# Chain rows as fp32 in one row group each, moved from SBUF to SBUF, in place of three bf16 parts through DRAM

**Profiler page.** The page is one execution under the profiler, slowest core; times in us unless marked ns, Lnnn a source line. Parts: engine busy times, 40 slices in busy tenths (PEclk is TensorE's granted clock), DMA queues, the critical chain, the costliest instruction groups (busy, mean ns, idle before and its releaser), DMA issues.

```text
span 2100.5 us, 28484 instructions
## 1 busy us (share of the span) xinstructions
PE 1626.7 (77%) x9380; PEld 822.4 (39%) x9380; DVE 1925.2 (92%) x2932; ACT 1505.6 (72%) x1894; POOL 576.1 (27%) x504
## 2 busy tenths in 40 slices
PE   5788778778877877778777878878778877777764
PEld 3433334443443443334443343444333444343322
DVE  4689999999999999999999999999999999999994
ACT  3777777777777777777777777768678777777650
POOL 4222223232323232223232223233123323132211
PEclk9878999899999899989999989989899999999866
DMA  4777667767766766766776776776777776776760
GB/s 124 180 182 188 172 171 189 184 168 190 187 176 179 187 173 175 186 175 177 187 177 171 186 178 172 188 180 180 178 182 181 186 178 171 176 187 176 184 168 15
DMA packets 109074, 365.76 MB, mean 174 GB/s; under 512 B 10011, under 2 KB 60394, under 8 KB 75776
## 3 DMA queue, kind: packets, MB, share of 16 engines
q1 hardware_dynamic: 105856, 361.84, 67.9%
q0 software_dynamic: 3072, 2.10, 0.6%
HBM read 306.88 MB, written 50.33 MB: 170 GB/s over the span
## 4 chain that ended last, share of the span: by engine, by line
DVE 46%; PE 29%; issue 11%; ACT 7%; DMA 4%; POOL 1%; DVEq 0%; SPq 0%; POOLq 0%; ACTq 0%
DVE g_ps L916 18%; DVE h L930 16%; PE pj L749 8%; PE pj L691 7%; DVE xc L875 6%; PE y_ps L632 5%; PE v_ps L607 5%; ACT dec L454 4%; DMA rt<-ln_rows 3%; DVE dl L885 2%; ACT dec L458 1%; DVE st L848 1%; DMA e<-in_emb,ids_sb 1%; DVE v L968 1%; PE pj L715 1%
## 5 line engine op out<-in xcount | busy, mean ns | idle before, releaser
L930 DVE SCALAR_TENSOR_TENSOR h<-xr,bs,g_ps 128x512 f32<-128x512 f32 x1024 | 720.1, 745 | 18.2
L454 ACT ACTIVATE dec<-v_ps 128x1024 f32<-128x1024 f32 x512 | 524.8, 1025 | 244.2 <-PE v_ps L607 244.1
L916 DVE TENSOR_TENSOR g_ps<-dec,h 128x1024 f32<-128x1024 f32 x512 | 659.1, 1287 | 27.0 <-ACT dec L458 5.1
L458 ACT ACTIVATE dec<-dec 128x1024 f32<-128x1024 f32 x512 | 540.3, 1055 | 0.0
L607 PE MATMUL v_ps<-rt,sel_v 72*128 72x512 bf16 x1024 | 341.8, 418 | 221.9 <-ACT dec L454 184.1
L632 PE MATMUL y_ps<-h,cw 128*32 128x512 f32 x2048 | 304.7, 669 | 201.9 <-DVE h L930 201.6
L607 PEld LDWEIGHTS v_ps<-rt,sel_v 72*128 72x128 bf16 x1024 | 65.5, 98 | 591.3 <-issue 488.6
L691 PE MATMUL pj<-w_eff,xc 128*128 128x512 f32 x512 | 240.4, 614 | 0.0
L383 POOL TENSOR_TENSOR dl<-dl,ln_parts 128x512 f32<-128x512 f32 x64 | 87.3, 1364 | 368.9 <-ACT dl L516 368.9
L875 DVE SCALAR_TENSOR_TENSOR xc<-xi,conv_w_sb,xc 128x256 f32<-128x256 f32 x384 | 187.0, 556 | 0.0
L376 POOL TENSOR_TENSOR ve<-mv,ln_eps 128x2 f32<-128x2 f32 x32 | 33.7, 1055 | 534.1 <-DVE mv L851 534.1
(11 more groups left out here) (101 smaller groups left out, 1939.1 us busy)
## 6 DMA issues: line engine op xcount, KB each, us to landing
xr<-x_rows SPq DMA_DIRECT2D x256, 1024.0 KB, 7.2
ln_rows<-ln_parts SPq DMA_DIRECT2D x64, 384.0 KB, 8.7
rt<-ln_rows SPq DMA_DIRECT2D x256, 96.0 KB
x_rows<-xr_sb SPq DMA_DIRECT2D x64, 256.0 KB, 7.4
xi<-xi SPq DMA_DIRECT2D x31, 384.0 KB, 9.4
out<-e SPq DMA_DIRECT2D x64, 128.0 KB
w_in_sb<-in_w_in SPq DMA_DIRECT2D x1, 1024.0 KB
xr<-in_w_xd_t SPq DMA_DIRECT2D x1, 1024.0 KB, 7.4
```

The source lines that it names most:

```text
L454: act.activation(dec[:, p % DEC_RING, :, :], v_ps[:, :, :], ACT.Exp).then_inc(v_taken, 1)
L458: act.activation(dec[:, p % DEC_RING, :, :], dec[:, p % DEC_RING, :, :], ACT.Exp, scale=-1.0)\
L916: dve.tensor_tensor(g_ps[:, :, :], dec[:, p % DEC_RING, :, :], h[:, s % HALF, 2 * k:2 * k + 2, :], ALU.mult)\
L930: dve.scalar_tensor_tensor(out=h[:, hf, q, :], in0=xr[:, s % RING, q, :], scalar=bs[:, n % 2, step, q:q + 1], in1=g_ps[:, q % 2, :], op0=A ...
```

**Starting point.**

| | before |
|---|---|
| time, median of 3 | 2101.93 us |
| profiled execution, its own time | 2102.31 us |
| its span | 2100.5 us |
| TensorE busy | 1626.7 us (77%) |
| VectorE busy | 1925.2 us (92%) |
| ScalarE busy | 1505.6 us (72%) |
| GpSimd busy | 576.1 us (27%) |
| mean granted TensorE clock | 0.894 |
| DMA queue 1 | 361.84 MB, 67.9% of 16 engines |
| GpSimd L383, waiting for the logarithm | 368.9 us |
| TensorE weight load L607, waiting for `rt<-ln_rows` | 96.6 us in 63 times |
| TensorE L607, waiting for ScalarE L454 | 184.1 us in 154 times |
| VectorE L945, waiting for the output projection L749 | 36.9 us in 31 times |
| VectorE L940, waiting for TensorE L632 | 13.4 us in 33 times |

**Computes.**

```python
delta = softplus(delta @ W_dt + b_dt)          # after x_conv @ W_xproj
A = -exp(A_log)
def step(state, inp):
    x_t, d_t, B_t, C_t = inp
    decay = exp(d_t[:, :, None] * A)
    state = decay * state + B_t[:, None, :] * x_t[:, :, None]
    y_t = sum(state * C_t[:, None, :], axis=-1) + x_t * D
    return state, y_t
...
h = h + mamba(layernorm(h))
h = h + quantized_linear(layernorm(h))         # fp6 grid, blocks of 32
```

**Patch.** ScalarE takes the logarithm of delta once, in fp32, into `ln_sb`. The three bf16 parts, the GpSimd passes that formed them, the DRAM tensor and its stores are gone. For each slot SyncE issues four transfers from SBUF to SBUF in place of one load from DRAM: each moves the 8 rows of one chain to the first 8 partitions of that chain's group of 32 partitions in `rt`. The 16 rows of A_log are placed behind them at the start, from the input itself. `sel_v` is fp32 and stands once in each group of 32 partitions. The matmul of a chain reads the 24 rows of its own group, in fp32. The matmuls of a pair so stand in neighbouring row groups and write different PSUM banks, as before.

```diff
@@ -43,7 +43,7 @@
     SLOTS = W * STEPS * HALF
     PER_W = STEPS * HALF
     HIST = (TAPS - 1) * BATCH
-    ROWS_V = PARTS * B8 + PARTS * NS
+    ROWS_V = B8 + NS
     E_RING, SZ_RING, DEC_RING, XC_RING, RING = 6, 5, 6, 3, 4
     FIRST, LAST = -24, SLOTS + 26
 
@@ -67,9 +67,9 @@
         conv_w_sb = sb("conv_w_sb", [P, DT, TAPS])
         conv_b_sb = sb("conv_b_sb", [P, DT])
         d_sb = sb("d_sb", [P, DT])
-        parts_sb = sb("parts_sb", [96, 2 * DI + DM], bf16)
+        parts_sb = sb("parts_sb", [96, DI + DM], bf16)
         ident = sb("ident", [P, P])
-        sel_v = sb("sel_v", [ROWS_V, NS, B8], bf16)
+        sel_v = sb("sel_v", [P, NS, B8])
         one3 = sb("one3", [96, P], bf16)
         mask = sb("mask", [P, B8])
         neg_half = sb("neg_half", [P, NT])
@@ -83,11 +83,11 @@
         sz = sb("sz", [P, SZ_RING, DI])
         su = sb("su", [P, DI])
         dl = sb("dl", [P, DI])
-        ln_parts = sb("ln_parts", [P, PARTS, DI], bf16)
+        ln_sb = sb("ln_sb", [P, NT, DI])
         xr_sb = sb("xr_sb", [P, NT, DI])
         d_diag = sb("d_diag", [P, DT, P])
 
-        rt = sb("rt", [ROWS_V, RING, Q, DI], bf16)
+        rt = sb("rt", [P, RING, DI])
         xr = sb("xr", [P, RING, Q, DI])
         dec = sb("dec", [P, DEC_RING, 2, DI])
         h = sb("h", [P, HALF, Q, DI])
@@ -124,8 +124,11 @@
         wf = xr[:, 2, 0, 0:KT * DM].rearrange("p (a k) -> p a k", a=KT)
         wv = xr[:, 2, 1, 0:KT * DM].rearrange("p (a k) -> p a k", a=KT)
         wc = xr[:, 2, 2, 0:KT * DM].rearrange("p (a k) -> p a k", a=KT)
-        SPLIT = 2 * DI + DM
+        SPLIT = DI + DM
         stage = xr[0:96, 3, :, :].rearrange("p q d -> p (q d)")[:, 0:SPLIT]
+
+        def chain_rows(q):
+            return slice(BLK * q, BLK * q + ROWS_V)
 
         ids_loaded = sem("ids_loaded")
         x_weights = sem("x_weights")
@@ -256,17 +254,12 @@
             sp.wait_ge(stage_cleared, 1)
             sp.dma_start(stage[:, 0:DI], b_dt.broadcast_to([96, DI])).then_inc(split_rows, 16)
             sp.dma_start(stage[:, DI:DI + DM], bias_ffn.broadcast_to([96, DM])).then_inc(split_rows, 16)
-            for r in range(PARTS):
-                sp.dma_start(stage[32 * r:32 * r + NS, DI + DM:SPLIT], a_log_t).then_inc(split_rows, 16)
+            for q in range(Q):
+                sp.dma_start(rt[BLK * q + B8:BLK * q + ROWS_V, :, :],
+                             a_log_t.unsqueeze(1).broadcast_to([NS, RING, DI])).then_inc(a_placed, 16)
             sp.dma_start(w_bc_sb[:, :, :], w_bc).then_inc(bc_weights, 16)
             for dst, src in ((w_out_sb[:, :, :], w_out), (d_sb[:, :], d_skip)):
                 sp.dma_start(dst, src).then_inc(out_weights, 16)
-            sp.wait_ge(split_step, 6)
-            for r in range(PARTS):
-                row = PARTS * B8 + NS * r
-                sp.dma_start(rt[row:row + NS, :, :, :].rearrange("p r q d -> p (r q) d"),
-                             parts_sb[32 * r:32 * r + NS, DI + DM:SPLIT].unsqueeze(1)
-                             .broadcast_to([NS, RING * Q, DI])).then_inc(a_placed, 16)
 
             def load_x(s):
                 tile, half = divmod(s, 4)
@@ -285,21 +278,17 @@
             def load_ln(s):
                 tile, half = divmod(s, 4)
                 n, j = divmod(tile, NT)
-                sp.wait_ge(ln_stored[j], 16 * (n + 1))
+                sp.wait_ge(ln_done, tile + 1)
                 if s >= RING:
                     sp.wait_ge(v_ready, 2 * (s - RING + 1))
-                rows = ln_rows[tile, :, half * BLK:(half + 1) * BLK, :].rearrange("r (b q) d -> r b (q d)", q=Q)
-                sp.dma_start(rt[0:PARTS * B8, s % RING, :, :].rearrange("p q d -> p (q d)"), rows)\
-                    .then_inc(rt_loaded[s % RING], 16)
+                for q in range(Q):
+                    first = half * BLK + q
+                    sp.dma_start(rt[BLK * q:BLK * q + B8, s % RING, :],
+                                 ln_sb[first:first + Q * (B8 - 1) + 1:Q, j, :]).then_inc(rt_loaded[s % RING], 16)
 
             def store_x(n, j):
                 sp.wait_ge(xrow_copied, NT * n + j + 1)
                 sp.dma_start(x_rows[NT * n + j], xr_sb[:, j, :]).then_inc(x_stored[j], 16)
-
-            def store_ln(n, j):
-                sp.wait_ge(parts_ready, NT * n + j + 1)
-                sp.dma_start(ln_rows[NT * n + j].rearrange("r p d -> p r d"), ln_parts[:, :, :])\
-                    .then_inc(ln_stored[j], 16)
 
             def store_out(n):
                 sp.wait_ge(f_added, n + 1)
@@ -318,13 +307,9 @@
                 n = window_at(s, -5)
                 if n is not None:
                     store_x(n, 0)
-                    store_ln(n, 0)
                 n = window_at(s, -3)
                 if n is not None:
                     store_x(n, 1)
-                n = window_at(s, -1)
-                if n is not None:
-                    store_ln(n, 1)
                 n = window_at(s, -10)
                 if n is not None:
                     if n + 1 < W:
@@ -377,16 +362,6 @@
                 pool.wait_ge(ln2_var, n + 1)
                 pool.tensor_tensor(rs2[:, :], ve2[:, :], neg_half[:, :], ALU.pow).then_inc(ln2_rstd, 1)
 
-            def split_ln(n, j):
-                done = NT * n + j
-                pool.wait_ge(ln_done, done + 1)
-                pool.tensor_tensor(dl[:, :], dl[:, :], ln_parts[:, 0, :], ALU.subtract).then_inc(rest1, 1)
-                pool.wait_ge(rest1, done + 1)
-                pool.tensor_copy(ln_parts[:, 1, :], dl[:, :]).then_inc(part2, 1)
-                pool.wait_ge(part2, done + 1)
-                pool.tensor_tensor(ln_parts[:, 2, :], dl[:, :], ln_parts[:, 1, :], ALU.subtract)\
-                    .then_inc(parts_ready, 1)
-
             def to_block_units(n):
                 pool.wait_ge(q_inv, n + 1)
                 pool.tensor_tensor(blocks(v), blocks(x2), over_blk(inv[:, :], NT * NBLK), ALU.mult)\
@@ -399,16 +374,15 @@
 
             def set_up():
                 pool.memset(sel_v[:, :, :], 0.0).then_inc(sel_step, 1)
-                for r in range(PARTS):
-                    pool.wait_ge(sel_step, 1 + r)
+                for q in range(Q):
+                    pool.wait_ge(sel_step, 1 + 2 * q)
                     pool.affine_select(out=sel_v[:, :, :], in_=sel_v[:, :, :], compare_op=ALU.not_equal, fill=1.0,
-                                       base=-B8 * r, pattern=[[0, NS], [-1, B8]], channel_multiplier=1)\
+                                       base=-BLK * q, pattern=[[0, NS], [-1, B8]], channel_multiplier=1)\
                         .then_inc(sel_step, 1)
-                for r in range(PARTS):
-                    pool.wait_ge(sel_step, 1 + PARTS + r)
+                    pool.wait_ge(sel_step, 2 + 2 * q)
                     pool.affine_select(out=sel_v[:, :, :], in_=sel_v[:, :, :], compare_op=ALU.not_equal, fill=1.0,
-                                       base=-PARTS * B8 - NS * r, pattern=[[-1, NS], [0, B8]], channel_multiplier=1)\
-                        .then_inc(sel_step if r < PARTS - 1 else sel_ready, 1)
+                                       base=-BLK * q - B8, pattern=[[-1, NS], [0, B8]], channel_multiplier=1)\
+                        .then_inc(sel_step if q < Q - 1 else sel_ready, 1)
                 pool.memset(one3[:, :], 0.0).then_inc(filled, 1)
                 pool.wait_ge(filled, 2)
                 for r in range(PARTS):
@@ -437,9 +408,6 @@
                     ln1(n)
                     if n == 0:
                         set_up()
-                n = window_at(s, -2)
-                if n is not None:
-                    split_ln(n, 1)
                 n = window_at(s, 15)
                 if n is not None:
                     ln2(n)
@@ -508,12 +476,10 @@
             def ln_delta(n, j):
                 tile = NT * n + j
                 act.wait_ge(delta_ready, tile + 1)
-                if j:
-                    act.wait_ge(ln_stored[0], 16 * (n + 1))
-                elif n:
-                    act.wait_ge(ln_stored[1], 16 * n)
-                act.activation(ln_parts[:, 0, :], dl[:, :], ACT.Ln).then_inc(ln_first, 1)
-                act.activation(dl[:, :], dl[:, :], ACT.Ln).then_inc(ln_done, 1)
+                if n:
+                    for r in range(RING):
+                        act.wait_ge(rt_loaded[r], 16 * Q * (tile - NT + 1))
+                act.activation(ln_sb[:, j, :], dl[:, :], ACT.Ln).then_inc(ln_done, 1)
 
             def copy_rows(n, j):
                 tile = NT * n + j
@@ -596,16 +562,17 @@
         def _(pe):
             def exponents(p):
                 s, k = divmod(p, 2)
-                pe.wait_ge(rt_loaded[s % RING], 16 * (s // RING + 1))
+                pe.wait_ge(rt_loaded[s % RING], 16 * Q * (s // RING + 1))
                 if p:
                     pe.wait_ge(v_taken, p)
                 else:
                     pe.wait_ge(w_eff_copied, DT)
-                    pe.wait_ge(a_placed, 16 * PARTS)
+                    pe.wait_ge(a_placed, 16 * Q)
```

(22 more changed lines are left out.)

**Outcome.** The kernel now needs 9.2% more time.

The kernel after takes 2295.3 us, the median of 4 runs (2292.7 to 2299.5), against 2101.3 us before, the median of 4 on the same chip. The ratio is 1.0922, with a 95% interval of 1.0897 to 1.0947. The prediction was 2057 us, in a range of 2025 to 2125 us.

A forecast was written before the change was run, and what follows sets the result against it. VectorE was taken to set the pace. Removed GpSimd passes were to save 45 us, longer TensorE pairs to add nothing to VectorE's waits: 2102 - 45 gives 2057 us, range 2025 to 2125.

The forecast's parts named there:

- VectorE is slowed by GpSimd, and the removed passes give back 45 us: Decay products and convolution taps on VectorE: 60 us excess from GpSimd, three quarters of it, 45 us, given to the removed passes.
- Row groups overlap: Exponent matmuls on TensorE: two fp32 matmuls in two row groups overlap, as four in column groups did in 1.06 us.
- A pair costs 0.43 us more: Exponent pair on TensorE: about 0.43 us now, about 0.43 us more in fp32, 7 us a window of 65 us.
- TensorE has that time to spare, and VectorE's waits for it do not change: TensorE's idling, 4.5 us ahead of the output projection alone, covers 7 us a window; net on VectorE's waits, nothing.
- Less idling may keep the clock up: TensorE, which ran the output projection at half clock after idling: less idling may even keep its clock up; no size given.
- The other side: Row groups do not overlap, a pair costs 1.28 us more, 20 us a window; TensorE-bound at about 2200 us; slower 0.20.
- The four small loads have slack in front of them: The four loads a slot cost issue time on their queue, with slack in front of them; nothing added to the time.

**Why the prediction was wrong.**

The main cause of the measured outcome: the exponent matmuls in fp32 hold TensorE for 1.06 us a pair in place of 0.43 us, which is more than the time that TensorE had to spare, so that VectorE now waits for it; and in that state TensorE's stretches at half clock, which before were mostly hidden, lengthen the windows. With the matmuls alone turned to one bf16 pass, and everything else of the change kept, the kernel takes 2043.4 us in place of 2295.3 us.

- **VectorE is slowed by GpSimd, and the removed passes give back 45 us: right in the mechanism, and in the size by luck.** With those passes alone left out the kernel of before takes 2064.0 us in place of 2104.7 us, 41 us less. The decay products and convolution taps lost 61.5 us of VectorE; waits took 20 us back. The share was wrong both ways (the removed passes caused all of the excess, not three quarters, but not all of it reaches the time), and the errors cancelled. The two multiplications a window that stayed begin 0.2 us behind a decay product, and then GpSimd gives way, 1.94 us in place of 1.05. The Trainium skill's page "GPSIMD Engine Reference", section "Specifications", says that GpSimd shares its SBUF interfaces with VectorE, with contention for VectorE instructions with two SBUF inputs. This case agrees: the two groups that got faster have two inputs in SBUF; the state update, which reads one of its inputs from PSUM, stays at 745 ns before and after.

- **Row groups overlap: right.** Two fp32 matmuls in neighbouring row groups take 1.13 us together, while a single fp32 matmul of 512 columns on the full array holds it for about 0.86 us (two records, 0.43 us apart). The Trainium skill's page "TensorEngine Tiling (Array Packing)", section "Key Properties", says that tiles operate independently and that changing the tiling mode drains TensorE. The trace agrees with the first. For the second it shows that a pair holds TensorE for 1.06 us and not for 0.86 us; no run separates that 0.2 us into a drain and something else, but the one-pass bf16 pair in the same row groups has a rest of 0.12 us too (0.33 us, of which one pass of 512 columns at the rate of 0.43 us for two is 0.21 us).

- **A pair costs 0.43 us more: mis-sized.** It is 0.63 us, so 512 pairs cost 323 us and not 220 us. The prediction took 0.86 us for the overlapped fp32 pair, though the four fp32 matmuls in column groups that it cites take 1.06 us, and the next matmul starts 1.00 us after they did.

- **TensorE has that time to spare, and VectorE's waits for it do not change: this is the step that failed.** The prediction set 7 us a window against idle time of TensorE, of which it named 4.5 us ahead of the output projection (the whole is 14 of 65 us), and put nothing for VectorE's waits. What longer pairs could use up were the waits for the engine that leads. Those were 201.6 us in all, 6.3 us a window, and so less even than the 7 us predicted and far less than the 10 us measured. TensorE used all but 9.3 us of them, 192 us; the pairs needed 323 us more, so that 131 us had no place. The other large wait, 184.1 us for ScalarE's exponentials, did not take them up but grew to 215.8 us: each pair must itself wait until ScalarE has read the one before it out of PSUM. Other work did fit there: with matmuls of zeros laid into those waits of the kernel after, TensorE did 137.2 us more work, and the kernel took 160 us less. VectorE's two waits for TensorE, which were put at no change, grew by 242.5 us.

- **Less idling may keep the clock up: wrong.** Mean granted clock fell from 0.894 to 0.874. TensorE's idle time ahead of the output projection did not go: before, it waited 4.50 us there for VectorE, and after, it waits 3.73 us for ScalarE, which loads two tables and takes the SiLUs of a later window meanwhile. Before, the projection ran at half clock and still came only 0.41 us late for VectorE in that window (36.9 us in 31 times over the run); after, it runs at half clock and VectorE waits 5.45 us (160.5 us in 32 times). The rows show the clock at full or at half, so the time at half clock is (1 - 0.874) x 2 x 2290.9 = 577 us after and 445 us before. With zeros in the two waits it is 184 us, and the kernel takes 2135.1 us, 160 us less. With one-pass bf16 pairs, which leave VectorE in the lead, the same zeros bring only 22 us: they take 73 us of loss to the half clock away there and 197 us here, so a part of the difference is that they lift the clock less. Of the 252 us that fp32 costs, 114 us remain when both kernels have the zeros.

- **The other side was put at 2200 us, by row groups that do not overlap.** They do, and the time came out higher still.

- **The four small loads have slack in front of them: right in the kernel after, where they are no part of the loss.** TensorE waited less for the rows than before (its weight loads 10.1 us in place of 96.6 us), and with all four transfers kept, one-pass pairs make the kernel 61 us faster than before. There the slack is used up: the weight loads wait 130.6 us for the rows. How much of the 20 us beyond the GpSimd passes comes from the single logarithm, the missing DRAM trip or the 0.33 us pair was not tried.

As a check with bf16 exponent matmuls, no row groups and no new transfers: five bf16 matmuls for each pair of the kernel before, 1.08 us of TensorE, take it to 2253.1 us. The rest up to 2295.3 us goes with a lower mean clock, 0.874 against 0.917, whose cause stays open.

An estimate from TensorE's side, in us, adds the longer pairs, the change in time lost to the half clock, (1 - mean clock) x span, and the changes in TensorE's three large waits. It comes within 4 us of each difference of the profiled spans:

| | from before to after | from one-pass bf16 pairs to after | the same, both with zeros in the waits |
|---|---|---|---|
| 512 pairs hold TensorE longer | 323 | 374 | 374 |
| lost to the half clock | 66 | 55 | -69 |
| waits for VectorE's state | -192 | -145 | -133 |
| waits for ScalarE's exponentials | 32 | 20 | -22 |
| waits for the rows | -35 | -56 | -27 |
| sum | 194 | 248 | 123 |
| difference of the spans | 190 | 245 | 121 |

So the longer pairs are the largest term in each column. Waits take up a part of it, and the clock, which might have helped, adds to the loss wherever the waits are left idle.

**What to carry to other kernels.**

Before giving more work to an engine that does not lead, ask of each of its waits whether the added work can move into it, and do not count its idle share. Here the waits for the leading engine could be used, 6.3 us of 14 us a window. A wait in a loop with a third engine did not take a longer step of that same loop, though it took unrelated work. Look also at where in the period its clock falls: a stretch at half clock that is mostly hidden while another engine leads is mostly paid once this engine is waited for (22 of 73 us and 160 of 197 us here). When a change has a saving and a cost on different engines, as here (61 us against 252 us), the saving can be had alone if the costly part can be undone alone.

**What the runs showed of the hardware.**

- GpSimd passes over 128x512 and VectorE operations with two SBUF inputs slow each other, and the one that begins second mostly pays. A decay product that began 0.1 us behind the pass took 2.18 us in place of 1.23 (21 times); where it began 0.2 us ahead, it kept its 1.23 us and the pass took 2.0 us in place of 1.2 (8 times). A one-input cast that began 0.5 us into a decay product slowed both, to 1.56 and 1.49 us (29 times). In all, 64 tiles with three passes each cost VectorE 61.5 us. The state update, one of whose inputs is in PSUM, was not slowed.
- Two fp32 matmuls of 512 columns in neighbouring row groups hold TensorE for 1.06 us, two bf16 ones for 0.33 us. The Trainium skill's page "FP8 and Floating Point Precision", section "TensorE Precision Notes", gives true fp32 as 4 passes through the array. By that, as an estimate, the three further passes cost a pair 0.24 us each; 0.86 us for one full-array matmul in fp32 against 0.21 us in bf16 agrees with four passes.
- Matmuls of zeros in a wait raised the granted clock of the real work behind them (output projection 6.06 to 3.72 us), and 18 of them a window, 137.2 us of TensorE in the whole run, made the kernel 160 us faster. Where VectorE led, the same zeros brought 22 us.
- Fp32 pairs on 24 rows and bf16 matmuls on 72 rows that hold TensorE equally long (1.06 and 1.08 us) went with different mean clocks, 0.874 and 0.917. The cause is open.
